# A graph kernel whose row of inverse norms travels by two DMAs through DRAM instead of a transpose on TensorE

**Trace summary.** The page is one execution under the profiler, slowest core; times in us unless marked ns, Lnnn a source line. Parts: engine busy times, 40 slices in busy tenths (PEclk is TensorE's granted clock), DMA queues, the critical chain, the costliest instruction groups (busy, mean ns, idle before and its releaser), DMA issues.

```text
span 1271.0 us, 22570 instructions
## 1 busy us (share of the span) xinstructions
PE 1245.6 (98%) x6422; PEld 1053.9 (83%) x6422; DVE 1106.1 (87%) x3244; ACT 643.5 (51%) x1318; POOL 727.2 (57%) x1547
## 2 busy tenths in 40 slices
PE   9999999999999999999999999999999999999994
PEld 8888888888888888888888888888888888888872
DVE  6588989898898888889998898988889998899986
ACT  5445445555455555555555554555554555554542
POOL 3155556665556665556655656666556666555553
PEclk9999999999999999999999999999999999999996
DMA  7102222212222211222211232221222221221101
GB/s 287 55 12 93 96 91 99 91 44 80 91 91 99 91 55 69 91 99 91 91 68 56 91 99 91 91 75 49 91 99 91 97 85 34 89 99 59 67 34 42
DMA packets 42696, 105.48 MB, mean 83 GB/s; under 512 B 3504, under 2 KB 3632, under 8 KB 38576
## 3 DMA queue, kind: packets, MB, share of 16 engines
q1 hardware_dynamic: 42672, 105.20, 23.3%
HBM read 71.63 MB, written 33.55 MB: 83 GB/s over the span
## 4 chain that ended last, share of the span: by engine, by line
PE 82%; DVE 7%; POOL 6%; issue 5%; POOLq 1%; ACT 0%; DVEq 0%
PE hu_ps L317 27%; PE v_ps L327 25%; PE s_ps L366 11%; PE kv_ps L355 6%; PE l_ps L382 6%; POOL ht L679 2%; PE s_ps L397 1%; DVE res L653 1%; PE s_ps L402 1%; DVE x L520 1%; POOL rstd L721 1%; POOLq L236 1%; PE s_ps L395 1%; PE s_ps L393 1%; DVE stats L660 1%
## 5 line engine op out<-in xcount | busy, mean ns | idle before, releaser
L317 PE MATMUL hu_ps<-ht,u_w 128*128 128x512 f32 x1902 | 474.5, 391 | 0.0
L317 PEld LDWEIGHTS hu_ps<-ht,u_w 128*128 128x128 f32 x1902 | 349.2, 188 | 66.1
L327 PE MATMUL v_ps<-vo_w,ht 128*128 128x512 f32 x1536 | 384.1, 399 | 0.0
L327 PEld LDWEIGHTS v_ps<-vo_w,ht 128*128 128x128 f32 x1536 | 279.0, 188 | 54.4
L366 PEld LDWEIGHTS s_ps<-hu,ht 128*128 128x128 f32 x1536 | 201.1, 191 | 10.0
L366 PE MATMUL s_ps<-hu,ht 128*128 128x256 f32 x1536 | 204.2, 283 | 0.0
L679 POOL TENSOR_TENSOR ht<-xt,ht 128x512 fp32r<-128x512 f32 x128 | 185.0, 1457 | 4.6 <-ACT ht L435 4.6
L520 DVE TENSOR_TENSOR hu<-hu_ps,hu 128x512 fp32r<-128x512 f32 x254 | 169.1, 666 | 3.7 <-ACT hu L461 3.4
L719 POOL TENSOR_SCALAR var_eps<-moments 128x2 f32<-128x2 f32 (+1 forms) x129 | 30.0, 232 | 248.4 <-DVE moments L613 248.4
L475 ACT ACTIVATE p_sb<-s_ps 128x256 f32<-128x256 f32 x128 | 49.2, 384 | 222.4 <-PE s_ps L366 222.4
L653 DVE TENSOR_TENSOR res<-kv_ps,xn 128x512 f32<-128x512 f32 x128 | 88.2, 689 | 69.0 <-PE kv_ps L355 68.7
(11 more groups left out here) (115 smaller groups left out, 2015.0 us busy)
## 6 DMA issues: line engine op xcount, KB each, us to landing
xt<-xt_dram SPq DMA_DIRECT2D x32, 1024.0 KB, 5.3
xn<-x_dram SPq DMA_DIRECT2D x32, 1024.0 KB, 5.3
out_dram<-y SPq DMA_DIRECT2D x128, 256.0 KB, 2.0
xt<-w_lang_dram SPq DMA_DIRECT2D x4, 256.0 KB, 3.5
xt<-w_grav_dram SPq DMA_DIRECT2D x1, 1024.0 KB, 7.6
xn<-w_v_dram SPq DMA_DIRECT2D x1, 1024.0 KB, 9.9
xn<-w_ot_dram SPq DMA_DIRECT2D x1, 1024.0 KB, 12.0
bias<-bias_dram SPq DMA_DIRECT2D x1, 256.0 KB, 9.0
```

What stands on the lines that cost most here:

```text
L317: mm = pe.matmul(ps[:, :], u_w[:, a, kind, row_at[d] + c - d, :], ht[:, b, (m // C) % 2, d, :, :], start=(d == 0 and (a, b) == PASSES[0]), ...
L327: mm = pe.matmul(v_ps[:, :], ht[:, a, (m // GROUP) % 2, c, m % GROUP, :], vo_w[:, b, c, :], start=(c == 0 and (a, b) == PASSES[0]), stop=( ...
```

**Timings so far.**

| what | value |
| --- | --- |
| median of 3 runs (lowest, highest) | 1273.58 us (1273.19, 1273.82) |
| the profiled execution: its own time, its span | 1273.03 us, 1271.0 us |
| granted TensorE clock, mean | 0.991 of full speed |
| busy: PE, DVE, POOL, ACT | 98%, 87%, 57%, 51% |
| chain that ended last, by engine | PE 82%, DVE 7%, POOL 6%, issue 5% |
| DVE, mean of one: `edges` L627 and its accumulator read | 0.299 + 0.079 us |
| POOL, mean of one: `floored` L728, `coef` L743, `shift` L748, `sq_floor` L703 | 0.318, 0.341, 0.419, 0.228 us |
| SyncE, one issue of the output store (L280, at 607.87 us) | 0.33 us |

**Computes.**

```python
z_l = h @ W_lang.T; z_g = h @ W_grav.T; v = h @ W_V.T
zn  = z_l / max(norm(z_l), EPS)                     # one inverse norm per node
A_l = max(zn @ zn.T, 0) * not_eye
A_g = exp(-max(sq + sq.T - 2 z_g @ z_g.T, 0) / (2 sigma**2)) * not_eye
K_l = A_l*adj / max(sum(A_l*adj, -1), EPS);  K_g likewise
K   = w_l * K_l + (1 - w_l) * K_g
x   = layernorm(h + (K @ v) @ W_O.T)
x   = layernorm(x + (adj * adj).T @ x + bias)
```

**Modification.** The transpose of the inverse norms leaves TensorE. SyncE stores the column of 128 inverse norms to DRAM (4 bytes per partition), waits, and loads it again as a row repeated over 128 partitions; GpSimd multiplies it by the mask (which DVE did from PSUM), into a buffer of its own. On DVE, `edges_l` moves behind `res1`, `near` moves next to `scores`, and `kmix`, `res2` and `kmat` change places with their neighbours. On GpSimd `share` moves up and the two `floored` operations change places, the one that needs `edges_l` last. The store of the output moves ahead of the loads on SyncE.

```diff
--- before.py
+++ after.py
@@ -157,6 +157,10 @@
         x1_set, x1_hi, x1_lo = sem("x1_set"), sem("x1_hi"), sem("x1_lo")
         l1_mm, res2_set, stats2, moments2 = sem("l1_mm"), sem("res2_set"), sem("stats2"), sem("moments2")
         var_set, rstd_set, shift_set, y_set = sem("var_set"), sem("rstd_set"), sem("shift_set"), sem("y_set")
+
+        norm_dram = nc.dram_tensor("norm_scratch", [2, P], F32, kind="Internal").ap()
+        norm_out, norm_in = sem("norm_out"), sem("norm_in")
+        norm_row, norm_mask = w1f[:, 0, :], adj
 
         xn_groups = x_d.rearrange("(g b) n d -> g n b d", b=GROUP)
 
@@ -265,6 +269,17 @@
             sp.dma_start(xt[:, 0], xt_d[2]).then_inc(xt_in[0], 16)
 
             def slot(m, t, n):
+                if m < B:
+
+                    sp.wait_ge(norm_set, n[m + 1])
+                    sp.dma_start(norm_dram[m % 2], inv_norm[:, m % 2:m % 2 + 1]).then_inc(norm_out, 16)
+                    sp.wait_ge(norm_out, 16 * (m + 1) + 16 * PAIR * t)
+                    if m >= 1:
+                        sp.wait_ge(over_norm, n[m])
+                    sp.dma_start(norm_row, norm_dram[m % 2].partition_broadcast(P)).then_inc(norm_in, 16)
+                if m >= 4:
+                    sp.wait_ge(y_set, n[m - 3])
+                    sp.dma_start(out_d[m - 4 + PAIR * t], y[:, m % 2, :]).then_inc(y_free[m % 2], 16)
                 group = m // C + 3
                 if m % C == 2 and group < GROUPS:
 
@@ -275,9 +290,6 @@
 
                     sp.wait_ge(res1_set, n[m - 1])
                     sp.dma_start(xn[:, group % 2], xn_groups[group + 2 * t]).then_inc(xn_in[group % 2], 16)
-                if m >= 4:
-                    sp.wait_ge(y_set, n[m - 3])
-                    sp.dma_start(out_d[m - 4 + PAIR * t], y[:, m % 2, :]).then_inc(y_free[m % 2], 16)
 
             run(sp, slot)
             for k in range(2):
@@ -392,10 +404,7 @@
                     pe.wait_ge(p_out, n[m + 1])
                     pe.transpose(s[:, 0:P], p_sb[:, m % 2, 0:P], ident[:, :])
                     pe.wait_ge(p_down_set, n[m + 1])
-                    pe.transpose(s[:, P:2 * P], p_down[:, :], ident[:, :])
-                    pe.wait_ge(norm_set, n[m + 1])
-                    pe.transpose(s[:, 2 * P:3 * P], inv_norm[:, m % 2:m % 2 + 1].broadcast_to([P, P]),
-                                 ident[:, :]).then_inc(turned, 1)
+                    pe.transpose(s[:, P:2 * P], p_down[:, :], ident[:, :]).then_inc(turned, 1)
                 if 1 <= m <= B:
 
                     pe.wait_ge(k_set, n[m])
@@ -574,28 +583,30 @@
                 s = s_ps[m % 2]
                 if m < B:
 
+                    if m >= 1:
+                        dve.wait_ge(edges_l, n[m])
                     dve.wait_ge(p_out, n[m + 1])
                     dve.tensor_tensor_reduce(scores[:, :], p_sb[:, m % 2, 0:P], ident[:, :], 1.0, 0.0,
                                              ALU.mult, ALU.add, half_sq[:, m % 2:m % 2 + 1])
                     dve.tensor_tensor_reduce(near[:, :], p_sb[:, m % 2, P:2 * P], ident[:, :], -1.0, 0.0,
                                              ALU.mult, ALU.add, neg_half_sq[:, m % 2:m % 2 + 1]).then_inc(diag, 1)
+                if m < B:
+                    dve.wait_ge(v_hi, n[m + 1])
+                    rest(v[:, 1, m % 2, :], v_ps[:, :], v[:, 0, m % 2, :]).then_inc(v_lo, 1)
                 if 1 <= m <= B:
 
                     dve.wait_ge(coef_set, n[m])
                     dve.tensor_scalar(kmix[:, :], edges[:, q, 0, :], coef[:, q, 0:1], None, ALU.mult).then_inc(mix_l, 1)
-                if m < B:
-                    dve.wait_ge(v_hi, n[m + 1])
-                    rest(v[:, 1, m % 2, :], v_ps[:, :], v[:, 0, m % 2, :]).then_inc(v_lo, 1)
+                if 3 <= m <= B + 2:
+
+                    dve.wait_ge(l1_mm, n[m - 2])
+                    if m >= B:
+                        dve.wait_ge(y_set, n[m - 4])
+                    dve.tensor_tensor(res2[:, (m - 3) % 2, :], l1_ps[:, :], bias[:, :], ALU.add).then_inc(res2_set, 1)
                 if 1 <= m <= B:
                     dve.wait_ge(mix_l, n[m])
                     dve.scalar_tensor_tensor(kmat[:, :], edges[:, q, 1, :], coef[:, q, 1:2], kmix[:, :],
                                              ALU.mult, ALU.add).then_inc(k_set, 1)
-                if 3 <= m <= B + 2:
-
-                    dve.wait_ge(l1_mm, n[m - 2])
-                    if m >= B:
-                        dve.wait_ge(y_set, n[m - 4])
-                    dve.tensor_tensor(res2[:, (m - 3) % 2, :], l1_ps[:, :], bias[:, :], ALU.add).then_inc(res2_set, 1)
                 if 2 <= m <= B + 1:
 
                     dve.wait_ge(ident_set, 1)
@@ -616,18 +627,10 @@
                     dve.wait_ge(turned, n[m + 1])
                     dve.wait_ge(diag, n[m + 1])
                     dve.tensor_tensor(scores[:, :], s[:, 0:P], p_sb[:, m % 2, 0:P], ALU.add).then_inc(scores_set, 1)
-                    dve.tensor_tensor(edges[:, m % 2, 1, :], s[:, 2 * P:3 * P], mask[:, :], ALU.mult).then_inc(over_norm, 1)
+                    dve.tensor_tensor(near[:, :], s[:, P:2 * P], p_sb[:, m % 2, P:2 * P], ALU.add).then_inc(gauss_arg, 1)
                 if 1 <= m <= B:
                     dve.wait_ge(kt_hi, n[m])
                     rest(kt[:, 1, q, :], s_ps[q][:, 0:P], kt[:, 0, q, :]).then_inc(kt_lo, 1)
-                if m < B:
-
-                    dve.wait_ge(scores_set, n[m + 1])
-                    dve.wait_ge(over_norm, n[m + 1])
-                    dve.scalar_tensor_tensor(edges[:, m % 2, 0, :], scores[:, 0:P], 0.0, edges[:, m % 2, 1, :],
-                                             ALU.max, ALU.mult, accum_out=degree[:, m % 2, 0:1]).then_inc(edges_l, 1)
-
-                    dve.tensor_tensor(near[:, :], s[:, P:2 * P], p_sb[:, m % 2, P:2 * P], ALU.add).then_inc(gauss_arg, 1)
                 if m < B - GROUP:
                     dve.wait_ge(hu_hi[1], n[m + 5])
                     rest(hu_out(1, m + C, 1), by_graph(hu_ps[1][:, :]), hu_out(0, m + C, 1)).then_inc(hu_lo[1], 1)
@@ -639,7 +642,6 @@
                 if m < B:
 
                     dve.wait_ge(gauss_exp, n[m + 1])
-                    dve.wait_ge(edges_l, n[m + 1])
                     dve.scalar_tensor_tensor(edges[:, m % 2, 1, :], gauss[:, :], 1.0, mask[:, :],
                                              ALU.min, ALU.mult, accum_out=degree[:, m % 2, 1:2]).then_inc(edges_g, 1)
                 if 1 <= m <= B:
@@ -652,6 +654,12 @@
                         dve.wait_ge(xn_in[group % 2], 16 * (group // 2 + 1) + 16 * t)
                     dve.tensor_tensor(res1[:, :], kv_ps[:, :], xn[:, ((m - 1) // GROUP) % 2, (m - 1) % GROUP, :],
                                       ALU.add).then_inc(res1_set, 1)
+                if m < B:
+
+                    dve.wait_ge(scores_set, n[m + 1])
+                    dve.wait_ge(over_norm, n[m + 1])
+                    dve.scalar_tensor_tensor(edges[:, m % 2, 0, :], scores[:, 0:P], 0.0, norm_mask[:, :],
+                                             ALU.max, ALU.mult, accum_out=degree[:, m % 2, 0:1]).then_inc(edges_l, 1)
                 if 2 <= m <= B + 1:
                     dve.wait_ge(x1_hi, n[m - 1])
                     rest(x1[:, 1, m % 2, :], x1f[:, :], x1[:, 0, m % 2, :]).then_inc(x1_lo, 1)
@@ -708,6 +716,9 @@
 
                     pool.tensor_scalar(exp_bias[:, p:p + 1], neg_half_sq[:, p:p + 1], inv_s2, None,
                                        ALU.mult).then_inc(bias_set, 1)
+                    pool.wait_ge(ident_set, 1)
+                    pool.wait_ge(norm_set, n[m + 1])
+                    pool.tensor_scalar(share[:, p, 0:1], inv_norm[:, p:p + 1], w_l, None, ALU.mult).then_inc(share_set, 1)
                 if 2 <= m <= B + 2:
 
                     a, b = (0 if m <= B + 1 else 1), (2 if m >= 3 else 1)
@@ -723,17 +734,16 @@
                 split_next(1)
                 if m < B:
 
+                    pool.wait_ge(norm_in, 16 * (m + 1) + 16 * PAIR * t)
+                    pool.tensor_tensor(norm_mask[:, :], norm_row, mask[:, :], ALU.mult).then_inc(over_norm, 1)
+
+                    pool.wait_ge(ident_set, 1)
+                    pool.wait_ge(edges_g, n[m + 1])
+                    pool.tensor_scalar(floored[:, p, 1:2], degree[:, p, 1:2], EPS, None, ALU.max)
                     pool.wait_ge(ident_set, 1)
                     pool.wait_ge(edges_l, n[m + 1])
                     pool.tensor_scalar(floored[:, p, 0:1], degree[:, p, 0:1], inv_norm[:, p:p + 1], EPS,
-                                       ALU.mult, ALU.max)
-                    pool.wait_ge(ident_set, 1)
-                    pool.wait_ge(edges_g, n[m + 1])
-                    pool.tensor_scalar(floored[:, p, 1:2], degree[:, p, 1:2], EPS, None, ALU.max).then_inc(deg_floor, 1)
-
-                    pool.wait_ge(ident_set, 1)
-                    pool.wait_ge(norm_set, n[m + 1])
```

(14 more changed lines are left out.)

**After the run.** New time over old: 1.7747, so slower.

| | before | changed |
| --- | --- | --- |
| median | 1273.63 us | 2259.86 us (2251.92 to 2269.66, 4 runs) |
| ratio to before, 95% interval | 1 | 1.7747 (1.7714 to 1.7780) |
| span of the profiled execution | 1271.0 us | 2250.2 us |
| granted TensorE clock, mean | 0.991 | 0.801 |
| time from graph to graph | 9.36 us | 16.89 us |

The 9.41 us of the earlier trace rows are the distance of one pair of transposes.

What follows compares the result with a forecast made beforehand. The prediction took TensorE, 98% busy, to bound the kernel: 13 us for the transpose and 3.8 us of waiting, about 17 us saved, gave 1257 us; about 5 us of stalls made it 1262 us, range 1253 to 1290.

Steps and rivals of the forecast that it cites:

- dropping the transpose: On TensorE: the transpose's 13 us and its 3.8 us wait for the inverse norm go, about 17 us over 128 graphs.
- 5 us of stalls: Second layer on TensorE: `edges_l` delays the low part of `x1` by 0.38 us; about 5 us of the gain taken off.
- closes a loop: Through successive graphs, from `edges_l` via GpSimd, two DMAs and mask back: 8.1 us, with hand-overs near 9.
- hand-overs: Between the steps of the loop through successive graphs: they bring its 8.1 us to near 9.
- the DMA term: Store and load of the row: nearly 2 us each, about 4 us in all, reckoned from the output store's 2.0 us.
- just fits: The loop through successive graphs, near 9 us with hand-overs, stays within TensorE's slot of 9.3 us.
- way to a slower time: 0.33 us per issue and slow hand-overs make the loop 9.6 us, near 1297 us; any slower time had chance 0.30.
- the sum: For the whole kernel: about 17 us gained on TensorE, about 5 us taken off for stalls, giving 1262 us.

**Why the prediction was wrong.**

The main cause: the store of 128 neighbouring 4-byte values into 512 bytes of DRAM took 7.1 us to land, and the load of that row 5.0 us. These 12.1 us stand in a loop from graph to graph whose other steps take 4.8 us, so a graph takes 16.9 us instead of 9.4, and 128 graphs end at 2260 us instead of 1274. With the same 4-byte values stored 512 bytes apart, and a row loaded that nothing had written, store and load took 1.4 and 3.2 us and the kernel 1336 us.

- That TensorE bounds the kernel before and that dropping the transpose is worth some 17 us, less 5 us of stalls: roughly borne out. With the store left out and a row of `adj` loaded, TensorE was again 98% busy and the time 1264.4 us (a single run), against 1273.0 us for the kernel before beside it. In the changed kernel this gain is lost in waits of TensorE of about 5 us per graph (680 us over 128).
- That the new order closes a loop through `edges_l`, GpSimd's chain, the two DMAs and the mask: right, and its steps without the DMAs were sized rightly in sum. The prediction had 4.1 us for them and hand-overs of nearly 1 us; measured are 4.8. Single terms were off both ways: `floored` took 0.60 us for 0.32, `coef` 0.20 for 0.34.
- The step that failed is "I reckon with nearly 2 us each, about 4 us in all": the DMA term was mis-sized by a factor of three, 12.1 us for 4. It was read from the output store, 256 KB in 2.0 us. That row has 128 pieces of 2 KB, each in a place of its own; the new store has 128 pieces that share 512 bytes. The number of pieces is the same, and with the 4-byte pieces 512 bytes apart the landing was even shorter, 1.4 us.
- The load was mis-sized too. Right behind the 4-byte store it took 5.0 us from the row just written and 3.2 us from a row of `adj`, which took the time from 2260 to 2039 us. Behind a store of whole 512-byte rows it took 2.9 us from the row just written, so it isn't the reading of a fresh row as such; why a row written in 4-byte pieces loads more slowly, no run shows.
- That the loop "just fits" TensorE's slot is shown only for less than the assumed 4 us of DMAs. With 128 rows of 512 bytes stored, the store took 1.5 us and the load 2.9, 4.4 in all, and a graph took 9.72 us and the kernel 1321 us, slower than before; with the store left out and 3.1 us of load it fitted, at 1264 us. No run had 4.0. The prediction set a mean loop of near 9 us against a slot of 9.3. In the run of 1321 us, the masks between 300 and 540 us followed each other after 9.9 to 11.1 us where one of GpSimd's splits of `ht` stood between mask and store, and after 8.9 to 9.8 us elsewhere; that the slower rounds can't be made up because TensorE bounds the others is argued and wasn't tried. The prediction's way to a slower time named this loop, but at 9.6 us and 1297 us, since it too took 2 us per DMA.
- The reordering by itself, which the sum didn't price apart from 5 us of stalls, cost 15 us: with the row from TensorE again and everything else as changed, the kernel took 1287.8 us (ratio to before 1.0114, 1.0097 to 1.0131). Some 9.5 us of it are TensorE's wait for `inv_norm` ahead of that transpose, 13.7 us in all for 4.2 before, which falls away with the transpose.

The Trainium skill, page "DMA: Bandwidth & Descriptors", section Specifications, says that below 512 bytes a transfer becomes a read-modify-write. No run here shows that step itself, and the times bear it out only in part: 128 pieces of 4 bytes landed in 1.4 us, no later than 128 rows of 512 bytes (1.5 us), and in 7.1 us where all of them fell into the same 512 bytes. That read-modify-writes of one block wait for each other would fit both times, but it stays an assumption.

The granted TensorE clock fell from 0.991 to 0.801 on average, and the matmuls behind the waits of about 5 us took 674 ns against 399 before. The fall goes with the waits and isn't a cause of the time: in the changed kernel, with another row loaded and with no load, at granted clocks of 0.80, 0.84 and 0.91, the loop less its DMAs stayed at 4.8 to 4.9 us. Nor is contention: before the first output store of the changed kernel was issued, store and load already took 7.1 and 4.8 us, and GpSimd's `recip` and `rstd` took 0.73 and 0.71 us in both kernels.

**What to carry to other kernels.**

A round trip through memory that replaces a transpose must be priced by a DMA of the same pattern; here it counted whether the small pieces landed side by side, and not how many bytes they had. Before a latency is put between two engines, add up the loop that it closes from one iteration to the next, the in-order queue of the issuing engine included, and keep a clear margin to the slot of the bounding engine. If a column must go through DRAM, store its values apart: 512 bytes apart, the store took 1.4 us for 7.2. What a load that gathers them would take wasn't tried here.

**What the runs showed of the hardware that wasn't expected.**

- 128 values of 4 bytes stored side by side in 512 bytes of DRAM landed in 6.4 to 9.9 us (median 7.1); 512 bytes apart in 1.4 to 2.6 us (median 1.4); 128 rows of 512 bytes in 1.5 to 3.4 us (median 1.5).
- A row of 512 bytes repeated into 128 partitions loaded in 5.0 us right behind such a store of the same row, in 3.2 us from a row that nothing had written, and in 2.9 us from a row just written by a store of 128 whole rows.
- A wait for a DMA on the engine that issues the DMAs is itself a loop: with no engine using the row, SyncE's own wait for the store made 11 us per graph, and the kernel took 1521 us (ratio 1.1931, 1.1904 to 1.1959). A 4-byte store issued 0.4 us behind a 256 KB store landed in 10.1 us there, and the 256 KB store in 8.0.
